# A second pair by plain products, adapter rows in one transfer per slot, and the mixing table kept in memory

## The chip, the cores and the metric

One NeuronCore of a Trainium2 chip runs the whole program. Its engines work side by side, each through its own list of instructions, and wait for each other on semaphores: TensorE (PE; its weight loads are PEld), VectorE (DVE), ScalarE (ACT), GpSimd (POOL) and SyncE (SP), which issues all the transfers here, one after the other. The metric is device time in microseconds of one execution, the lower the better; the median of three runs of the kernel before is 464.67 us (464.26 to 466.12).

## The reference

A conditioning network gives each of 64 batches eight attention weights. With them a 64 x 64 matrix and a bias are mixed per batch, and applied to x along its 64 channels. On the result runs a linear layer of 1024 x 1024, to which batches of some positions add a low-rank adapter. x is added to the end.

```python
h = gelu(cond @ W0 + b0); h = gelu(h @ W1 + b1)
att = softmax(h @ W2 + b2)                         # 64 x 8
agg_w = einsum('bk,koi->boi', att, weight)         # 64 x 64 x 64
agg_b = att @ bias_k                               # 64 x 64
y = einsum('boi,bih->boh', agg_w, x) + agg_b[:, :, None]     # 64 x 64 x 1024
# linear layer with adapters, adapter chosen per batch from start indices
out = einsum('bsd,od->bso', y, ffn_weight) + ffn_bias
out += where(use_lora[b], (y @ A[adapter[b]].T) @ B[adapter[b]].T, 0)
return x + out
```

## The kernel before, in words

The kernel turns the order round: it first multiplies x by the weight (z = x W, with the 48 rows of the three adapters' A behind the 1024 columns), then mixes the rows of z per batch. A tile is two batches (two slots of 64 rows); 32 tiles make 16 pairs, and the pair is the unit of the loops (q = 0 to 15). All products are in fp32r, with each operand split into a high and a low part (hi x hi, hi x lo, lo x hi), so that a chunk of work is 4 chunks of the contraction x 2 parts x 3 = 24 matmuls of 268 columns.

Pair 0 is done by **plain** products (L1120): eight units of 24 matmuls, two tiles x two halves of the contraction x two halves of the columns, summed in `group_a` (tile 0) and `group_x` (tile 1). Pairs 1 to 15 are done by Strassen's scheme in Winograd's form: **seven products** P1, P2, P6, P7, P5, P3, P4 (L1141) of sums of blocks. Its left operands are x blocks and the sums S1 to S4 (`left_sum`, `left_high`, `left_low`), its right operands the weight's blocks B11, B21, B22 and T1 to T4, which are differences of blocks of the raw weight, made on VectorE (`w_sum`) and split (`t_op_high` on ScalarE, L601; `t_op_low` on VectorE, L807). The quadrants of z come from the products through `copy_p1`, `make_c11` to `make_c21` in the slab `u`, and are split into `z_hi` and `z_lo` (`z_high`, `z_low`).

Then each tile is mixed: **mix_p** (L1175) applies the tile's block matrix `blk_f` to the adapter columns and gives `t_parts`; **mix_z** (L1185) runs four matmuls per half tile: three of `blk` x z, and one (L1201) of `t_parts` x `b_sel`, whose 104 rows hold the adapter's B of both slots in three groups (hi, hi, lo), three rows per slot of `ws` (the sums of the weight's rows, by which the mixed bias is multiplied) and two of the bias. `add_x` (L899) adds x from `xo`, and SyncE stores.

The sums of the weight have a path of their own in pair 1: nine loads of `wn_sb` (L392, four places in turn), nine sums on ScalarE (`sum_wn`, L662), `sum_cases` on VectorE, a turn on TensorE (`ws_ps`, L1249), a split (`ws_hi`, L755; `ws_lo`, L1030), three stores to `ws_scratch` (L513) and loads by case into `b_sel` (`fill_ws`, L417). `wn_sb` lies over `xo` and `b_sel`, so these are filled only when the sums are done.

The order is written out by hand on each engine, for pair 1, for a loop over 2 to 14, and for pair 15. SyncE's round in pair q (L545) is: store the second tile of pair q-2, load x of pair q+1, second tile (load `xo`, then `refill`, L532), `blk_f` (L525), first tile's refill, store, `xo`. A refill is, per slot, a read of the slot's case (`value_load`), three transfers of 16 rows from `up_scratch` and one of `ws_scratch`; then one of `tm_scratch` into `t_parts`. The mixing table `mix` (32 tiles x 64 columns on 128 partitions, 1 MB) is made by `mixing` (L1210) and `evict_mix` (L656) during pair 0 and stays in SBUF; `load_blk` (L401) copies from it.

Of the kernel before, what the change touches and what calls it, by code (L numbers as in the profile page):

```python
# [5 lines left out]
BATCH = 64  # L6
# [53 lines left out]
LOW_T = SR  # L60
# [10 lines left out]
UP_DMAS = SLOTS * (GROUPS + 1) + 1  # L71
UP_W = LR * HID // P
BIAS_W = HID // P
FILL_W = RANK * HID // P

CONST_PARTS = {"batch_of_row": TILES, "slots": GROUPS * SLOTS, "parity": SLOTS, "batches": BATCH}
# [11 lines left out]
def adaln_ffn(nc, x, x_t, cond_pack, b2, mixw, bias_k, wa, up_b, b_rows, w_rows, a_rows, starts, consts, out):  # L88
# [7 lines left out]
    up_dram = nc.dram_tensor("up_scratch", [GROUPS, NCASE * RANK, HID], F32, kind="Internal").ap()  # L96
    ws_dram = nc.dram_tensor("ws_scratch", [SUM_ROWS, NCASE, HID], F32, kind="Internal").ap()
    tm_dram = nc.dram_tensor("tm_scratch", [TM_ROWS, BATCH, CHAN], F32, kind="Internal").ap()
    bias_dram = nc.dram_tensor("bias_scratch", [2, HID], F32, kind="Internal").ap()

    ctx = ExitStack()
    with ctx:
# [24 lines left out]

        def op_hi(k):  # L130
# [39 lines left out]
        mix = sb("mix", [P, TILES, CHAN])  # L170
# [57 lines left out]

        x_first_in = [sem(f"x_first_in{k}") for k in range(4)]
# [111 lines left out]
        def all_pairs(engine, body):  # L341

            body(1)
            with engine.Fori(2, LAST) as q:
                body(q)
            body(LAST)

        def prod_by(q, name, part=NPART - 1):

            return q * PRODS + (OPS.index(name) * NPART + part + 1 - PRODS)  # L350

        def sum_by(q, name):
            return q * len(SUMS) + (SUMS.index(name) + 1 - len(SUMS))
# [29 lines left out]
        def _(sp):  # L383
            def load_first(k):
                i, j = FIRST_X[k]
                sp.dma_start(x_half(i, j), x_t[0][:, i, j * XC:(j + 1) * XC]).then_inc(x_first_in[k], 16)
# [19 lines left out]
            def fill_b(j, i):  # L406

                for slot in range(SLOTS):
                    case = sp.value_load(case_i[0:1, bass.ds(j * SLOTS + slot, 1)], min_val=0, max_val=NCASE - 1)
                    for g in range(GROUPS):  # L410
                        lo = g * SR + slot * RANK
                        sp.dma_start(b_sel[lo:lo + RANK, i, :].bitcast(F32),  # L412
                                     up_dram[g, bass.ds(case * RANK, RANK), :]).then_inc(up_in[i], 16)
# [3 lines left out]
            def fill_ws(j, i):  # L417
                for slot in range(SLOTS):
                    case = sp.value_load(case_i[0:1, bass.ds(j * SLOTS + slot, 1)], min_val=0, max_val=NCASE - 1)
# [3 lines left out]

            def fill_up(j, i):
                for slot in range(SLOTS):
                    case = sp.value_load(case_i[0:1, bass.ds(j * SLOTS + slot, 1)], min_val=0, max_val=NCASE - 1)
                    for g in range(GROUPS):
                        lo = g * SR + slot * RANK
                        sp.dma_start(b_sel[lo:lo + RANK, i, :].bitcast(F32),  # L429
                                     up_dram[g, bass.ds(case * RANK, RANK), :]).then_inc(up_in[i], 16)  # L430
                    lo = MISC + slot * SUM_ROWS
# [890 lines left out]
```

## Time and profile before

| | |
|---|---|
| median of three runs | 464.67 us |
| the profiled execution, its own time | 464.47 us |
| its span, first to last instruction | 462.6 us |
| busy: PE, PEld, DVE, ACT | 424.0, 406.6, 329.6, 158.5 us |
| mean granted clock of TensorE | 0.952 |
| moved by transfers | 75.67 MB, mean 164 GB/s |

The profile is one execution on the chip. The span is 1.87 us shorter than that execution's own time. Times in the views count from the span's start. In rows of a timeline stand start, length, engine, line, operation and what is written and read, and in brackets how long the engine had been idle and what ended that. A granted clock of 1.00 is 2.4 GHz, 0.50 is 1.2 GHz. SPq is SyncE's queue; L412, L421 and L429 there are the loads of `b_sel`.

### The profile page before, as it was taken

The page shows a single profiled execution, that of the slowest core. Times are in us where ns is not written, and L with a number is a line of the kernel's source. Part 1 is how long each engine was busy: PE and PEld are TensorE (multiplying, and loading weights), DVE is VectorE, ACT ScalarE, POOL GpSimd, SP SyncE. Part 2 cuts the span into 40 slices and gives each one's busy share as a digit, 9 for nine tenths or more (in the row PEclk, how much of TensorE's full clock was granted, in tenths as well). Part 3 has the DMA queues.
Part 4 walks back from the last instruction along what each step waited for, and adds up shares of the span by engine and source line. Part 5 has one row for each costly group of instructions (what it writes and reads, how often), then busy time and mean ns, then how long its engine had stood idle before and what let it go on. Part 6 is the DMA issues. An engine that isn't in the chain of part 4 may idle for free.

```text
span 462.6 us, 10019 instructions
## 1 busy us (share of the span) xinstructions
PE 424.0 (92%) x3107; PEld 406.6 (88%) x3107; DVE 329.6 (71%) x619; ACT 158.5 (34%) x301; POOL 2.5 (1%) x12
## 2 busy tenths in 40 slices
PE   5999681399999999999999999999999999999982
PEld 5999671299999999999999999999999999999961
DVE  2888960585959597786778686959688686868471
ACT  5697350241414142332324141514233232415020
POOL 2000000000000000000000000000000000000000
PEclk8899795599999999999999999999999999999996
DMA  7985113544564737373636455463737373645244
GB/s 250 317 310 184 45 43 132 175 175 115 166 168 149 200 123 210 102 238 97 228 91 205 127 173 171 162 177 127 215 97 231 113 215 90 235 103 184 72 171 158
DMA packets 34557, 75.67 MB, mean 164 GB/s; under 512 B 13016, under 2 KB 14460, under 8 KB 34544
## 3 DMA queue, kind: packets, MB, share of 16 engines
q1 hardware_dynamic: 34544, 75.51, 52.8%
q8 instruction: 7, 0.11, 0.1%
q14 instruction: 6, 0.05, 0.0%
HBM read 56.71 MB, written 17.72 MB: 161 GB/s over the span
## 4 chain that ended last, share of the span: by engine, by line
PE 80%; DVE 6%; SPq 6%; DMA 4%; issue 2%; ACT 1%; DVEq 0%
PE group_a L1166 35%; PE group_x L1166 26%; PE out_ps L1194 9%; PE out_ps L1201 3%; PE group_a L1137 3%; PE group_x L1137 2%; DMA w_raw<-in_wa 1%; SPq L429 1%; SPq L412 1%; DMA raw<-in_x_t 1%; DVE xs L832 1%; DVE wa_lo L809 1%; DMA blk_f<-mix 1%; ACT wn_sb L668 1%; PE spare_ps L1183 1%
## 5 line engine op out<-in xcount | busy, mean ns | idle before, releaser
L1166 PE MATMUL group_x<-wa_hi,xs 128*128 128x268 f32 x720 | 144.3, 291 | 4.0 <-DVE u L840 3.8
L1166 PE MATMUL group_a<-wa_hi,xs 128*128 128x268 f32 x840 | 141.0, 286 | 0.0
L1166 PEld LDWEIGHTS group_a<-wa_hi,xs 128*128 128x128 f32 x840 | 123.2, 188 | 2.4
L1166 PEld LDWEIGHTS group_x<-wa_hi,xs 128*128 128x128 f32 x720 | 117.0, 191 | 5.2 <-issue 4.6
L1166 PE MATMUL group_a<-wa_lo,xs 128*128 128x268 f32 x600 | 116.4, 288 | 0.0
L1166 PE MATMUL group_x<-wa_lo,xs 128*128 128x268 f32 x360 | 104.1, 289 | 0.0
L1166 PEld LDWEIGHTS group_a<-wa_lo,xs 128*128 128x128 f32 x600 | 91.7, 190 | 1.3
L615 ACT ACTIVATE xs<-raw 128x512 fp32r<-128x512 f32 x90 | 56.0, 625 | 94.6 <-PE group_x L1166 58.0
L618 ACT ACTIVATE z_hi<-u 128x536 fp32r<-128x536 f32 x60 | 38.9, 650 | 114.7 <-PE out_ps L1201 94.4
L1166 PEld LDWEIGHTS group_x<-wa_lo,xs 128*128 128x128 f32 x360 | 68.9, 191 | 0.7
L832 DVE TENSOR_TENSOR xs<-raw,xs 128x512 fp32r<-128x512 f32 x90 | 61.5, 684 | 1.4 <-ACT xs L615 1.4
L902 DVE TENSOR_TENSOR xo<-out_ps,xo 128x512 f32<-128x512 f32 x64 | 43.7, 684 | 10.7 <-PE out_ps L1201 10.5
L1201 PE MATMUL out_ps<-b_sel,t_parts 104*128 104x512 f32 x64 | 27.2, 424 | 19.1 <-DMA b_sel<-ws_scratch 11.5
L874 DVE TENSOR_TENSOR z_lo<-u,z_hi 128x536 fp32r<-128x536 f32 x60 | 42.4, 708 | 0.0
L891 DVE TENSOR_TENSOR blk_lo<-blk_f,blk_hi 128x128 fp32r<-128x128 f32 x32 | 9.1, 286 | 43.2 <-ACT blk_hi L650 43.2
L1201 PEld LDWEIGHTS out_ps<-b_sel,t_parts 104*128 104x128 f32 x64 | 12.8, 200 | 23.7 <-issue 14.2
L1194 PE MATMUL out_ps<-z_hi,blk_hi 128*128 128x512 f32 x64 | 26.7, 417 | 7.4 <-DVE xo L902 7.4
L816 DVE TENSOR_TENSOR s_raw<-raw 128x512 f32<-128x512 f32 x15 | 10.4, 692 | 27.8 <-DMA raw<-in_x_t 27.8
L650 ACT ACTIVATE blk_hi<-blk_f 128x128 fp32r<-128x128 f32 x32 | 9.6, 302 | 53.3 <-DMA blk_f<-mix 53.3
L1194 PE MATMUL out_ps<-z_hi,blk_lo 128*128 128x512 f32 x64 | 26.3, 410 | 0.0
L1194 PE MATMUL out_ps<-z_lo,blk_hi 128*128 128x512 f32 x64 | 26.2, 409 | 0.0
L840 DVE TENSOR_TENSOR u<-group_x,u 128x536 f32<-128x536 f32 x15 | 10.8, 717 | 14.1 <-PE group_x L1166 14.0
(125 smaller groups left out, 408.5 us busy)
## 6 DMA issues: line engine op xcount, KB each, us to landing
xo<-in_x SPq DMA_DIRECT2D x32, 512.0 KB, 4.1
out<-xo SPq DMA_DIRECT2D x30, 512.0 KB, 2.7
b_sel<-up_scratch SPq DMA_DIRECT2D x192, 64.0 KB
raw<-in_x_t SPq DMA_DIRECT2D x34, 256.0 KB, 4.2
raw<-in_x_t SPq DMA_DIRECT2D x15, 512.0 KB, 5.2
w_raw<-in_wa SPq DMA_DIRECT2D x8, 536.0 KB, 7.4
wn_sb<-in_w_rows SPq DMA_DIRECT2D x8, 512.0 KB, 7.3
blk_f<-mix SPq DMA_DIRECT2D x64, 16.0 KB, 2.1
```

The costliest lines, as they stand in the source:

```text
L615: act.activation(xs[:, PLACE[name], 0, :], left_raw(name), ACT.Copy).then_inc(xs_hi_ready[name], 1)
L618: act.activation(quad(z_hi, name), source, ACT.Copy).then_inc(z_hi_ready[name], 1)
L650: act.activation(blk_hi[:, i, :], blk_f[:, i, :], ACT.Copy).then_inc(blk_hi_ready, 1)
L816: dve.tensor_tensor(s1_raw[:], x_half(1, 0), x_half(1, 1), ALU.add).then_inc(s_made, 1)
L832: dve.tensor_tensor(xs[:, place, 1, :], left_raw(name), xs[:, place, 0, :].bitcast(F32), ALU.subtract).then_inc(xs_lo_ready[name], 1)
L840: dve.tensor_tensor(u[:, 1, :, :], acc_x, u[:, 0, :, :], ALU.add).then_inc(c11_made, 1)
L874: dve.tensor_tensor(quad(z_lo, name), source, quad(z_hi, name).bitcast(F32), ALU.subtract).then_inc(z_lo_ready[name], 1)
L902: dve.tensor_tensor(xo[:, i, HALVES[h]], out_ps[h][:], xo[:, i, HALVES[h]], ALU.add).then_inc(half_added, 1)
L1137: mm = pe.matmul(group[:, part, 0:PART], xs[:, place, x_part, own], w_part[:, c, cols], start=(j == 0 and c == 0 and k == 0), stop=(j == 1 ...
L1166: mm = pe.matmul(group[:, part, 0:PART], xs[:, place, x_part, own], w_part[:, c, cols], start=(c == 0 and k == 0), stop=(c == HK - 1 and k ...
L1194: pe.matmul(out_ps[h][:], blk[:, i, :], z[:, i, HALVES[h]], start=k == 0, stop=False)
L1201: pe.matmul(out_ps[h][:], t_parts[0:UP_ROWS, i, :], b_sel[0:UP_ROWS, i, HALVES[h]], start=False, stop=True).then_inc(half_done, 1)
```

## The change

- Pairs 0 and 1 are both done by plain products (`PLAIN_PAIRS = 2`); in pair 1 the halves of the columns come in the other order. Strassen's loops run from pair 2 on. On TensorE `mix_p` of pair 0 stands behind the first unit of pair 1, abc behind the fourth, `ws_ps` behind the sixth, and all four mix_z of pair 0 behind the last.
- The operands T1 to T4, the S of pair 2, the sums `sum_wn(3)` to `sum_wn(8)` and `sum_cases` stand in the list of pair 1 at other places; T2 and T4 no longer swap places with other operands.
- ScalarE copies the four quadrants of pair 1 out of PSUM, C22 into `c22_raw`. This lies over the slab of `mix`, in all pairs.
- So `mix` is stored to `mix_scratch` once it is made, and `load_blk` reads from there, after that store has landed.
- `up_scratch` is laid out by case, so that one transfer of 48 rows takes the place of three of 16 (`fill_ranks`); `t_low` then works on all 96 rows with a mask. The cases of a tile are read ahead of the wait for `half_done`. The rank rows of pair 0 and its `xo` are loaded ahead of the stores to `ws_scratch`.
- In pair 15 `mix_z(14, 1, 1)` stands before P5, and `mix_p` of pair 15 before and between the parts of P4; SyncE refills the last tile before it stores the tile of pair 14 and loads `xo`; VectorE and ScalarE take C22 first.

```diff
+PLAIN_PAIRS = 2
-PLAIN = [(i, j, n) for n in range(2) for j in range(2) for i in range(2)]
+PLAIN = [[(i, j, n) for n in order for j in range(2) for i in range(2)] for order in ((0, 1), (1, 0))]
-    up_dram = nc.dram_tensor("up_scratch", [GROUPS, NCASE * RANK, HID], F32, kind="Internal").ap()
+    up_dram = nc.dram_tensor("up_scratch", [NCASE, GROUPS, RANK * HID], F32, kind="Internal").ap()
+    mix_dram = nc.dram_tensor("mix_scratch", [TILES, P, CHAN], F32, kind="Internal").ap()
+        mix_place = slab("mix_slab", TILES * CHAN * 4)
+        mix = at("mix", [P, TILES, CHAN], mix_place)
+        c22_raw = at("c22_raw", [P, NPART, PART], mix_place)
...
# SyncE
-                    sp.dma_start(blk_f[own, i, own], mix[own, j, :]).then_inc(blk_in[i], 16)
+                    sp.dma_start(blk_f[own, i, own], mix_dram[j][own, :]).then_inc(blk_in[i], 16)
+            def fill_ranks(j, i, cases):
+                for slot, case in enumerate(cases):
+                    sp.dma_start(b_sel[slot * SLOT_ROWS:(slot + 1) * SLOT_ROWS, i, :].bitcast(F32),
+                                 up_dram[bass.ds(case, 1), :, :].rearrange("c g (r o) -> (c g r) o", o=HID)).then_inc(up_in[i], 16)
                 sp.dma_start(t_parts[MISC:BIAS, i, :].bitcast(F32),
                              tm_dram.rearrange("n b c -> n (b c)")[:, bass.ts(j, P)]).then_inc(up_in[i], 16)
...
-            sp.wait_ge(x0_lo, len(FIRST_X))
-            load_raw(1)
-            load_raw12(1)
+            for k in range(len(FIRST_X)):
+                sp.wait_ge(x0_lo, k + 1)
+                load_first(1, k)
...
-                sp.dma_start(rows[RANK * HID:].rearrange("(p f) -> p f", p=P), part[:, 0:UP_W].bitcast(F32)).then_inc(up_out, 16)
+                sp.dma_start(up_dram[1:NCASE, g, :].rearrange("c (p f) -> p c f", p=P),
+                             ranks.rearrange("p (c f) -> p c f", f=CASE_W)).then_inc(up_out, 16)
...
+            sp.wait_ge(mix_ready, OG // 2)
+            sp.dma_start(mix_dram.rearrange("t p o -> p t o"), mix[:]).then_inc(mix_out, 16)
+            for n in range(WN_PLACES, WN_PLACES + 2):
+                load_wn(n)
             sp.wait_ge(blk_cleared, 1)
-            sp.wait_ge(mix_ready, OG // 2)
+            sp.wait_ge(mix_out, 16)
             for i in range(2):
                 load_blk(i, i)
+            for n in range(WN_PLACES + 2, WN + 1):
+                load_wn(n)
...
+            sp.wait_ge(case_ready, 1)
+            cases = [[case_of(i, slot) for slot in range(SLOTS)] for i in range(2)]
+            sp.wait_ge(wn_summed, WN)
             for i in range(2):
                 sp.dma_start(b_sel[BIAS:UP_ROWS, i, :].bitcast(F32), bias_dram).then_inc(bias_in, 16)
-                fill_b(i, i)
+                fill_ranks(i, i, cases[i])
+            sp.wait_ge(wn_summed, WN + 1)
+            for i in range(2):
+                load_x(i, i)
             sp.wait_ge(ws_hi_ready, 1)
...
             for i in range(2):
-                fill_ws(i, i)
+                fill_sums(i, cases[i])
...
             all_pairs(sp, body)
+            refill(LAST, 1)
             store(LAST - 1, 1)
-            second_tile(LAST)
+            reload_x(LAST, 1)
# ScalarE, from the sums of pair 0 on
+            x_first_high(1, 0)
+            t_op_high(T1, 1)
+            sum_wn(3)
+            plain_high("12", acc_a, plain_by(0, 0, 1, 1))
+            x_first_high(1, 1)
+            x_first_high(1, 2)
+            sum_wn(4)
+            plain_high("22", acc_x, plain_by(0, 1, 1, 1))
+            x_first_high(1, 3)
             t_op_high(T2, 3)
...
+            act.wait_ge(plain_done, plain_by(1, 1, 0, 1))
+            t_op_high(T3, 2)
+            sum_wn(5)
+            t_op_high(T4, 4)
+            act.wait_ge(tm_out, 16)
+            act.wait_ge(plain_done, plain_by(1, 0, 1, 1))
+            act.activation(u[:, 0, :, :], acc_a, ACT.Copy).then_inc(c12_made, 1)
+            sum_wn(6)
...
# VectorE
-                low = slice(LOW_T, LOW_T + SR)
-                dve.tensor_tensor(t_parts[low, i, :], tile_ps[i][low, 0:P], t_parts[low, i, :].bitcast(F32),
-                                  ALU.subtract).then_inc(t_lo_ready, 1)
+                ranks = t_parts[0:MISC, i, :]
+                dve.scalar_tensor_tensor(out=ranks, in0=ranks.bitcast(F32), scalar=const["low_rows"][0:MISC, 0:1],
+                                         in1=tile_ps[i][0:MISC, 0:P], op0=ALU.mult, op1=ALU.add).then_inc(t_lo_ready, 1)
...
# TensorE
+            plain(1, 0)
+            for i in (1, 0):
+                mix_p(0, i)
+            for n in range(1, 4):
+                plain(1, n)
+            pe.wait_ge(a_rep_ready, 1)
+            pe.matmul(abc_ps, a_rep[:], ident[0:LR, 0:LR], start=True, stop=True).then_inc(abc_summed, 1)
+            plain(1, 4)
+            plain(1, 5)
+            pe.wait_ge(ws_col_ready, 1)
+            pe.matmul(ws_ps, ws_col[:].rearrange("p c n -> p (c n)"), ident[:], start=True, stop=True).then_inc(ws_turned, 1)
+            plain(1, 6)
+            plain(1, 7)
+            for i in range(2):
+                for h in range(NH):
+                    mix_z(0, i, h)
...
+                mix_z(q - 1, 1, 1)
+                products(q, "P5", "P3")
+                mix_p(q, 1)
+                product(q, "P4", 0)
+                mix_p(q, 0)
+                product(q, "P4", 1)
```

## Rows read from the trace of the kernel before

**Rows 1.** The page's 40 slices: TensorE's busy tenths and granted clock

```profile
PE   5999681399999999999999999999999999999982
...
PEclk8899795599999999999999999999999999999996
```

**Rows 2.** Stages: length, each engine's busy us, granted clock, DMA share, GB/s

```profile
40.80:95.80 55.00, 32.22 (x194) 29.30 (x193) 33.54 (x51) 19.47 (x32) 0.00 (x0) 0.72 0.33 109
95.80:121.30 25.50, 25.32 (x192) 24.41 (x191) 18.57 (x37) 7.94 (x16) 0.00 (x0) 1.00 0.40 128
396.35:421.30 24.95, 24.95 (x191) 24.23 (x190) 19.13 (x38) 7.89 (x17) 0.00 (x0) 1.00 0.53 162
420.80:462.60 41.80, 30.95 (x209) 27.71 (x207) 21.41 (x42) 7.34 (x17) 0.00 (x0) 0.92 0.44 146
```

**Rows 3.** The chain that ended last: start us, us, what

```profile
35.02 2.97 PE group_a L1137 x24
...
424.02 0.22 PE t_ps L1183 x2
...
427.20 0.70 PE out_ps L1194 x3
427.90 0.23 PE out_ps L1201
```

**Rows 4.** Waits of TensorE from 40 to 100: in total, times, longest

```profile
PE out_ps L1201 <- DMA b_sel<-ws_scratch: 11.5, 1, 11.5
PE out_ps L1194 <- DVE xo L902: 7.4, 1, 7.4
PE group_x L1166 <- DVE u L840: 3.8, 1, 3.8
```

**Rows 5.** Timeline of TensorE, pair 1 (start us, us, what)

```profile
54.61 0.56 PE L1166 MATMUL group_x<-wa_hi,xs 128*128 128x268 f32 x1 [3.83 <-DVE u L840]
...
59.87 0.29 PE L1166 MATMUL group_a<-wa_hi,xs 128*128 128x268 f32 x1
```

**Rows 6.** Timeline of SyncE's queue, where it has waited for the mixing table

```profile
30.31 2.47 SPq L404 DMA_DIRECT2D blk_f<-mix  x4
```

**Rows 7.** Stretches of 2 us: DMA share and GB/s are the last two

```profile
10.00:12.00 2.00, 1.68 (x7) 1.71 (x8) 1.89 (x3) 1.98 (x3) 0.00 (x0) 0.50 1.05 425
...
32.00:34.00 2.00, 2.00 (x19) 2.00 (x18) 1.97 (x2) 2.00 (x5) 0.00 (x0) 1.00 0.26 70
```

**Rows 8.** Transfers: packets from 34.2 to 34.5; two issue lines, us to landing

```profile
DMA packets 205, 0.05 MB, mean 175 GB/s; under 512 B 205, under 2 KB 205, under 8 KB 205
...
blk_f<-mix SPq DMA_DIRECT2D x64, 16.0 KB, 2.1
...
tm_scratch<-tm_sb SPq DMA_DIRECT2D x1, 96.0 KB, 3.9
```

**Rows 9.** Groups of instructions: line, engine, shapes, count | busy us, mean ns

```profile
L668 ACT ACTIVATE wn_sb<-wn_sb 128x1024 f32<-128x1024 f32 x8 | 8.4, 1048 | 0.0
...
L603 ACT ACTIVATE wa_hi<-w_raw 128x2144 fp32r<-128x2144 f32 x3 | 6.0, 1992 | 0.5 <-DVE w_raw L805 0.5
...
L809 DVE TENSOR_TENSOR wa_lo<-w_raw,wa_hi 128x2144 fp32r<-128x2144 f32 x2 | 4.8, 2387 | 0.0
```

**Rows 10.** Timeline from 60 to 80, the sums' way to their matmul

```profile
62.54 3.94 SPq L412 DMA_DIRECT2D b_sel<-up_scratch  x6
...
67.02 0.27 DVE L1030 TENSOR_TENSOR ws_lo<-out_ps,ws_hi 32x128 fp32r<-32x128 f32 x1
...
72.17 0.79 SPq L513 DMA_DIRECT2D ws_scratch<-ws_hi  x2
...
78.68 0.77 PE L1201 MATMUL out_ps<-b_sel,t_parts 104*128 104x512 f32 x1 [11.52 <-DMA b_sel<-ws_scratch]
```

**Rows 11.** Timeline of the end

```profile
456.83 0.79 PE L1201 MATMUL out_ps<-b_sel,t_parts 104*128 104x512 f32 x1 [5.73 <-DMA t_parts<-tm_scratch]
...
459.44 0.69 DVE L902 TENSOR_TENSOR xo<-out_ps,xo 128x512 f32<-128x512 f32 x1 [1.01 <-PE out_ps L1201]
```

More of the change, by code:

```diff
@@ L341, in all_pairs @@
         def all_pairs(engine, body):
-            body(1)
-            with engine.Fori(2, LAST) as q:
+            body(PLAIN_PAIRS)
+            with engine.Fori(PLAIN_PAIRS + 1, LAST) as q:
                 body(q)
@@ new lines, in _ @@
+            for n in range(7, WN + 1):
+                sum_wn(n)
+            left_high_first("A11", 0, 0)
+            act.wait_ge(ws_turned, 1)
+            act.activation(ws_hi[:], ws_ps, ACT.Copy).then_inc(ws_hi_ready, 1)
+            left_high_first("S3", 1, 0)
+            act.wait_ge(plain_done, plain_by(1, 0, 1, 0))
+            act.activation(u[:, 1, :, :], acc_a, ACT.Copy).then_inc(c11_made, 1)
+            left_high_first("A12", 0, 1)
+            act.wait_ge(plain_done, plain_by(1, 1, 1, 0))
@@ L982, in _ @@
             w_sum(T2, T2, T1, 2)
[L983 to L986 removed]
+            x_first_low(1, 0)
+            w_sum(T4, T4, T2, 3)
             z_low(0, "12", acc_a)
@@ L997, in _ @@
             t_op_low(T2)
-            left_low(1, "S2")
-            t_op_low(T3)
-            left_low(1, "S3")
+            for i in (1, 0):
+                t_low(0, i)
             for i in range(2):
                 blk_low(0, i)
+            dve.wait_ge(wn_summed, 1)
+            dve.tensor_copy(a_rep[:], a_sum[:, 0:1].to_broadcast([LR, P])).then_inc(a_rep_ready, 1)
+            t_op_low(T3)
+            dve.wait_ge(up_lo_ready, 1)
+            left_sum(PLAIN_PAIRS, "S1")
+            left_sum(PLAIN_PAIRS, "S3")
@@ L1004, in p_12 @@
+            sum_cases()
+            t_op_low(T4)
+            left_low(PLAIN_PAIRS, "A11")
+            left_sum(PLAIN_PAIRS, "S2")
+            dve.wait_ge(ws_hi_ready, 1)
+            dve.tensor_tensor(ws_lo[:], ws_ps, ws_hi[:].bitcast(F32), ALU.subtract).then_inc(ws_lo_ready, 1)
+            left_low(PLAIN_PAIRS, "S3")
             def p_12(q):
                 dve.wait_ge(c12_made, q)
-                p_chain(q, 0, 1, u[:, 0, 1, PART - LR:PART])
+                p_chain(q, 0, 0 if is_pair(q, 1) else 1, u[:, 0, 1, PART - LR:PART])
@@ L1008, in p_22 @@
             def p_22(q):
                 dve.wait_ge(c22_made, q)
-                p_chain(q, 1, 0, u[:, 1, 1, PART - LR:PART])
+                p_chain(q, 1, 1 if is_pair(q, 1) else 0, c22_raw[:, 1, PART - LR:PART])
+            p_12(1)
+            p_22(1)
+            left_low(PLAIN_PAIRS, "A12")
+            left_sum(PLAIN_PAIRS, "S4")
+            for h in range(NH):
+                add_x(0, 0, h)
+            z_low(1, "11", u[:, 1, :, :])
+            left_low(PLAIN_PAIRS, "S2")
+            z_low(1, "12", u[:, 0, :, :])
@@ L1073, in body @@
                 add_x(q - 1, 1, 0)
+                if not more:
+                    add_x(q - 1, 1, 1)
                 make_u4(q)
@@ L1243, in body @@
                 products(q, "P2")
-                if is_pair(q, 1):
-                    pe.wait_ge(a_rep_ready, 1)
-                    pe.matmul(abc_ps, a_rep[:], ident[0:LR, 0:LR], start=True, stop=True).then_inc(abc_summed, 1)
-                    products(q, "P6", "P7", "P5")
-                    pe.wait_ge(ws_col_ready, 1)
-                    pe.matmul(ws_ps, ws_col[:].rearrange("p c n -> p (c n)"), ident[:], start=True, stop=True).then_inc(ws_turned, 1)
-                    products(q, "P3")
-                    for i in range(2):
-                        for h in range(NH):
-                            mix_z(0, i, h)
-                    products(q, "P4")
-                    return
                 mix_z(q - 1, 0, 0)
@@ L1260, in body @@
                 mix_z(q - 1, 1, 0)
[L1261 removed]
+                if not is_pair(q, LAST):
+                    products(q, "P5", "P3", "P4")
+                    mix_z(q - 1, 1, 1)
+                    return
                 mix_z(q - 1, 1, 1)
[L1264 to L1269 removed]
+                products(q, "P5", "P3")
[3 more added lines that the diff above has]
+                product(q, "P4", 1)
+                for i in range(2):
+                    for h in range(NH):
+                        mix_z(q, i, h)
+            all_pairs(pe, body)
 def kernel(**inputs):
```

424 lines of the change are left out of this document (181 added, 243 removed).

## The prediction

> **What bounds the kernel now.** I read the page first [rows 1]: its 40 slices show where TensorE is not full (slices 0, 4 to 7 and the last) and where its clock is low. Then the stages [rows 2]. A middle pair takes 24.95 us and TensorE is busy for all of it, at 2.4 GHz. Such a pair is seven products of 24 matmuls at 2.97 us, four mix_z at 0.70 + 0.23 = 0.93 us and both mix_p at 0.44 us [rows 3]: 7 x 2.97 + 4 x 0.93 + 0.44 = 24.95. Nothing on another engine can shorten that. What can be gained lies in two stretches. From P1 of pair 1 (40.8) to P1 of pair 2 (95.8) it takes 55.0 us, and the granted clock is 0.72. The last pair with its rest takes 41.8 us.
>
> The work in the first stretch is a pair's 24.95 and two small matmuls (abc and ws_ps, 0.35 each), 25.7 us; so 29.3 us are waiting and slow clock. The waits of TensorE there are three, 22.7 us [rows 4]: 3.8 for the weight's split halves (behind VectorE's queue), 11.5 for the sums of the weight in `b_sel`, 7.4 for `add_x`. The other 6.6 us are TensorE at 1.2 GHz: after the wait of 3.8 us the 24 matmuls from 54.61 last until 59.87, 5.3 us and not 2.97 [rows 5].
>
> **The second plain pair.** It is eight units of 2.97 us (the rows of L1137 [rows 3]) where Strassen had seven products. TensorE's work from 40.8 to P1 of pair 2 becomes 8 x 2.97 + 0.44 + 4 x 0.93 + 0.7 = 28.6 us, 3.0 more than before. What it buys is time: T1 to T4, the sums over `w_rows` and the S of pair 2 are now wanted at about 70 and not at 44 to 60. The question is which of the moved chains comes last. I followed three, engine by engine.
>
> **(a) The mixing table through memory.** `mix_p(0)` follows the first unit of pair 1, ready at 43.8. In front of it now stand: the store of `mix` (1 MB in 4096 pieces of 256 B), a wait for its landing, and the load of `blk_f`. SyncE, which waits for the whole table, goes on at 30.3, as before [rows 6]. The transfers queued by then are drained at about 32 (after it their share is 0.26 [rows 7]); the three rank stores, now in 384 pieces each and not 128, add 768 packets, at most 1.1 us by the rate below; I take 0.5. The price of a small piece is in the store of `tm_sb`, 384 pieces of 256 B: 205 packets in 0.3 us, 683 a microsecond, 175 GB/s [rows 8]. 4096 / 683 = 6.0 us, so the data goes out from 32.5 to 38.5. The small store landed 3.9 us after its issue at 32.8, while its 384 packets at that rate are out by about 34.8; so 1.9 us for the landing: 40.4. Bounds: at the 425 GB/s of [rows 7] it would be 2.5 us; if the small store's whole 3.9 us grew with its pieces, 41.6 us. I take 6.0, because the row is the same direction, piece size and queue. Then four loads of `blk_f` (2.47 us to issue [rows 6], 2.1 to land [rows 8]): the second tile's at 44.7. Meanwhile ScalarE stands in `sum_wn(4)`, whose 512 KB queue behind the table; they land at about 40.5, then 1.05 for the sum [rows 9] and some 0.7 each for z_hi, z_low and p_chain give 43.7. So `mix_p(0)` waits 0.9 us; by the bounds 0, or 34 (rival 3).
>
> The Trainium skill ("DMA: Bandwidth & Descriptors", section "Why small descriptors are slow (HBM only)") prices a 256-byte piece at 11 cycles for 8 of payload. By that, an estimate is about 316 GB/s and 3.3 us for the table, and the wait of 0.9 us would go. The row here says 175 GB/s; its "Specifications" section, which wants 512 B for full rate, points the same way as the row.
>
> **(b) Operands.** ScalarE: T3 may start when the second unit is done (47.9), then `sum_wn(5)`, T4 and the copy of C12 (2.0 + 1.05 + 2.0 + 0.65 = 5.7 us [rows 9]): 53.7. The fifth unit, which wants that copy, can start at 0.9 + 43.8 + 0.44 + 3 x 2.97 + 0.35 = 54.4. Cover 0.7 us: no wait, and each microsecond more on ScalarE is one on TensorE. VectorE: from 44.4 three `t_op_low` at 2.39 [rows 9], and some 6 us of small ones (`number_cases`, t_low, blk_low, S1, S3, `sum_cases`): `ws_col` at 58, wanted at 60.3. T operands themselves are wanted at 78. The 3.8 us wait and its slow clock are gone.
>
> **(c) The sums of the weight.** `ws_ps` is turned after the sixth unit, 60.7. Before, from ws_lo's end (67.3) to the matmul that wanted the rows (78.68) were 11.4 us, because SyncE issued twelve rank loads (to 72.1), then three stores, then four loads with a case read ahead of each [rows 10]. Now four rank loads go out before, at 56.5, and the four cases are read at 50 to 53. ws_lo stands behind T4, A11 and S2 on VectorE: 62.0. Three stores 1.3 us and 1.5 landing, then two loads 0.9 and 1.6 landing make 67.3; TensorE is there at 60.7 + 2 x 2.97 + 0.7 = 67.3. But 1 MB of `xo` is now queued just ahead of those stores; at 425 GB/s it takes 2.5 us, over half of it before they come: I add 1.5 us of waiting (bounds 0 and 5.6, the latter if the path keeps its 11.4 us). `add_x` of the first half follows at once, so the 7.4 us go.
>
> P1 of pair 2 starts at 40.8 + 28.6 + 0.9 + 1.5 = 71.8, where it was 95.8: **24.0 us less**.
>
> **Pair 2 and the middle pairs.** In pair 2 SyncE is some 11 us later in its round than in a middle pair, since it begins `blk_f` for pair 1 only after the sums (67.9). The second tile's refill lands at about 86.5, wanted at 86.5. Before, this pair had 0.5 us over 24.95 [rows 2]; I take 0.5 more (bounds 0 and 2.5). From there on TensorE is full, so 13 pairs give nothing. The refill loses four transfers and 2 us of SyncE per tile; `t_low` works on 96 rows, not 32 (0.28 us, VectorE is busy 19.1 of 24.95); `blk_f` comes from memory (64 pieces of 256 B, 2.1 us to land before, with over 1 us of cover before ScalarE and VectorE stand behind it): all 0, and no gain is possible where TensorE never waits.
>
> **The end.** Before, the rest after P4 waits 5.7 us for the second tile's rows, which are loaded only after its store and `xo` [rows 11]. Now that refill stands ahead of the store, `mix_z(14,1,1)` ahead of P5, and mix_p(15) inside P4. Counted from P1: 24.95 + 0.44 + 0.2 = 25.6 at P4's end; last c21 0.6, z21 0.75, z_low 0.8, add_x 0.7 until 28.4; two mix_z, 0.95 each; add_x 0.8; to the end of the span 2.5, as before [rows 11]: 33.6 and not 41.8, **8.2 less**. `xo` of that tile would land at 28.5, wanted at 29.4; the rows at 24.
>
> **Sum.** Own time of the profiled execution 464.47 (span 462.6 and 1.87 around it; the median of the three runs is 464.67): 464.47 - 24.0 - 8.2 + 0.5 = 432.8, say **433**.
>
> **Rivals.** (1) The sums stay last: with the old 11.4 us, TensorE waits 5.6 and not 1.5, and the clock falls as it did after 3.8 us (2.3 for the next unit): 433 + 4.1 + 2.3 = 439. For it: a longer queue of transfers; against: eight fewer issues. (2) The end gives nothing: `xo` or the rows of the last tile are late by the old 5.7: 439. (3) The table is late. If the small store's time grows with its pieces, it lands at 32.5 + 41.6 = 74 and not 40.4, TensorE stands from 43.8 to 78, and with the slow clock after it the time is 433 + 33.6 + 2.3 = **469, slower than before**; it decides from a landing later than about 70. Against it stands the packet row. Half-way, at 12 to 20 us for the store, the wait is 7 to 15 us: 441 to 450. (4) The change doesn't do what it says: the waits of pair 1 come back in pair 2 whole, and the plain pair adds 3.0: 464.5 - 8.2 + 3.0 = 459.
>
> **How the numbers follow.** Forecast 0.60; (1) 0.17; (2) 0.09; (3) half-way 0.08, in full 0.04; (4) 0.02. With no wait at all it is 433 - 0.9 - 1.5 - 1.0 = 429.6, the lower end is 429. The upper end, 446, takes in (1), (2), both together and the shorter half of (3). A measurement can tell about 0.5%, 2.3 us, from no change. Faster 0.95, same 0.01, slower 0.04.
>
> **What will show it.** Right: `mix_p(0)` near 44.7, the wait of the first matmul with `b_sel` under 3 us, P1 of pair 2 near 72, granted clock 1.0 from 16 on, middle pairs of 24.95, 33.6 us from the last P1 to the end. Wrong: a landing of the table after 45; ScalarE idle ahead of `sum_wn(4)`; a wait of the fifth unit; middle pairs over 25.0; a wait for the last tile's `xo`.

## The result, and the profile after

| | before | after |
|---|---|---|
| median, us (lowest to highest, 4 runs each) | 464.47 (463.89 to 466.12) | 434.83 (434.57 to 435.97) |
| ratio, 95% interval | | 0.9352 (0.933 to 0.9373) |
| profiled execution, us (span) | 464.47 (462.6) | 434.7 (433.0) |

The kernel is 6.5% faster. 433 was predicted, in a range of 429 to 446. The page's slices of the changed kernel, to be held against [rows 1]:

```profile
PE   5999998999999999999999999999999999999996
PEclk8899998999999999999999999999999999999999
```

TensorE's hole in slices 4 to 7 is gone but for a dent in slice 6, where the clock dips too. The stages (length, busy us of TensorE, its weight loads, VectorE, ScalarE and GpSimd with their instructions, granted clock, DMA share, GB/s), which answer to [rows 2]; the first is the second plain pair with its mix_z:

```profile
40.50:73.64 33.14, 30.91 (x217) 28.74 (x217) 23.60 (x41) 20.03 (x36) 0.00 (x0) 0.95 0.52 157
73.64:100.03 26.39, 25.36 (x191) 24.30 (x190) 18.88 (x38) 7.93 (x16) 0.00 (x0) 1.00 0.64 201
374.35:399.30 24.95, 24.95 (x190) 24.23 (x189) 18.80 (x38) 7.93 (x16) 0.00 (x0) 1.00 0.55 162
399.30:433.00 33.70, 29.57 (x209) 27.38 (x207) 21.35 (x42) 7.68 (x17) 0.00 (x0) 1.00 0.50 165
```

55.0 us have become 33.1, a middle pair is what it was, and the last pair with its rest takes 33.7 where it took 41.8. Of the waits in [rows 4] one is left, in two pieces of 2.1 and 1.0 us:

```profile
PE out_ps L1228 <- DMA b_sel<-ws_scratch: 3.1, 2, 2.1
```

**The mixing table.** Timeline of the queue of SyncE, of ScalarE and TensorE (start us, us, what; idle time before and what ended it), the packets from 33 to 34, and the table's issue line (KB, us to landing), to be read against [rows 6] and [rows 8]:

```profile
31.54 0.39 SPq L488 DMA_DIRECT2D mix_scratch<-mix  x1
...
38.76 2.45 SPq L411 DMA_DIRECT2D blk_f<-mix_scratch  x4
...
40.57 1.06 ACT L685 ACTIVATE wn_sb<-wn_sb 128x1024 f32<-128x1024 f32 x1 [1.22 <-DMA wn_sb<-in_w_rows]
...
43.69 0.46 PE L1210 MATMUL spare_ps<-blk_f,p_sel 128*96 128x128 f32 x2
...
DMA packets 883, 0.24 MB, mean 241 GB/s; under 512 B 879, under 2 KB 879, under 8 KB 883
...
mix_scratch<-mix SPq DMA_DIRECT2D x1, 1024.0 KB, 7.2
```

The store lands at 38.7, `sum_wn(4)` starts at 40.57, and `mix_p(0)` runs at 43.69, right behind the first unit of pair 1; the list of waits from 30 to 100 has no row for it.

**The sums of the weight.** The same timeline from 59 on, which answers to [rows 10], with the issue line of the last `ws` store, and the stretch behind the wait as a stage:

```profile
59.37 0.84 SPq L431 DMA_DIRECT2D xo<-in_x  x2
...
60.84 0.27 DVE L1044 TENSOR_TENSOR ws_lo<-out_ps,ws_hi 32x128 fp32r<-32x128 f32 x1
...
61.19 0.81 SPq L520 DMA_DIRECT2D ws_scratch<-ws_hi  x2
...
66.71 1.58 SPq L427 DMA_DIRECT2D b_sel<-ws_scratch  x4
...
69.00 0.64 PE L1228 MATMUL out_ps<-b_sel,t_parts 104*128 104x512 f32 x1 [2.11 <-DMA b_sel<-ws_scratch]
69.44 0.63 PE L1221 MATMUL out_ps<-z_hi,blk_hi 128*128 128x512 f32 x1
...
73.17 0.40 PE L1221 MATMUL out_ps<-z_hi,blk_lo 128*128 128x512 f32 x1
...
ws_scratch<-ws_lo SPq DMA_DIRECT2D x1, 16.0 KB, 4.5
...
69.00:72.42 3.42, 3.42 (x8) 2.66 (x9) 1.66 (x3) 0.98 (x2) 0.00 (x0) 0.52 0.09 19
```

The stores go out right behind `ws_lo`, but SyncE goes on only at 66.7, since the last of them takes 4.5 us to land. The matmuls behind the wait take 0.63 us each until 72.4, and then 0.40 again: the granted clock is 0.52 from 69.0 to 72.4, the lower of the two levels (1.2 GHz).

### The profile page after: what moved, and what is told of

The parts are those of the page before. It is cut to its first block, busy times and chain, and to the rows that moved or that the text cites. A ratio compares the mean times of both kernels' runs of the same rounds, so it can differ in the third digit from the quotient of the medians.

```text
span 433.0 us, 9683 instructions
## 1 busy us (share of the span) xinstructions
PE 420.6 (97%) x3131; PEld 405.1 (94%) x3131; DVE 319.8 (74%) x604; ACT 159.7 (37%) x302; POOL 2.5 (1%) x12
## 4 chain that ended last, share of the span: by engine, by line
PE 83%; DMA 9%; DVE 3%; ACT 2%; SPq 2%; issue 1%; DVEq 0%; ACTq 0%
PE group_a L1193 37%; PE group_x L1193 27%; PE out_ps L1221 9%; PE out_ps L1228 3%; DMA wn_sb<-in_w_rows 2%; PE group_a L1166 2%; DMA out<-xo 2%; DMA raw<-in_x_t 2%; PE group_x L1166 1%; DMA w_raw<-in_wa 1%; DMA ws_scratch<-ws_lo 1%; DMA b_sel<-ws_scratch 1%; PE t_ps L1210 1%; PE spare_ps L1210 1%; DVE xo L934 1%
## 5 line engine op out<-in xcount | busy, mean ns | idle before, releaser
L1193 PE MATMUL group_a<-wa_hi,xs 128*128 128x268 f32 x896 | 175.8, 287 | 0.0
L1193 PEld LDWEIGHTS group_a<-wa_hi,xs 128*128 128x128 f32 x896 | 143.4, 188 | 1.9
L1193 PE MATMUL group_x<-wa_hi,xs 128*128 128x268 f32 x672 | 132.5, 287 | 0.0
L1193 PE MATMUL group_a<-wa_lo,xs 128*128 128x268 f32 x448 | 128.2, 286 | 0.0
L1193 PEld LDWEIGHTS group_x<-wa_hi,xs 128*128 128x128 f32 x672 | 107.5, 188 | 0.7
L1193 PE MATMUL group_x<-wa_lo,xs 128*128 128x268 f32 x336 | 96.2, 286 | 0.0
L1193 PEld LDWEIGHTS group_a<-wa_lo,xs 128*128 128x128 f32 x448 | 84.5, 189 | 1.8
L636 ACT ACTIVATE z_hi<-u 128x536 fp32r<-128x536 f32 x45 | 29.3, 654 | 93.2 <-PE out_ps L1228 82.3
L905 DVE TENSOR_TENSOR z_lo<-u,z_hi 128x536 fp32r<-128x536 f32 x45 | 31.9, 708 | 0.7 <-ACT z_hi L636 0.7
L1166 PE MATMUL group_a<-wa_hi,xs 128*128 128x268 f32 x144 | 27.2, 301 | 2.2 <-DVE wa_lo L831 2.2
L1228 PE MATMUL out_ps<-b_sel,t_parts 104*128 104x512 f32 x64 | 25.9, 405 | 3.1 <-DMA b_sel<-ws_scratch 3.1
L1166 PEld LDWEIGHTS group_a<-wa_hi,xs 128*128 128x128 f32 x144 | 23.0, 201 | 2.7 <-issue 2.6
L1166 PE MATMUL group_x<-wa_hi,xs 128*128 128x268 f32 x144 | 25.4, 289 | 0.0
L887 DVE TENSOR_TENSOR u<-group_a,u 128x536 f32<-128x536 f32 x14 | 10.0, 716 | 19.8 <-PE group_a L1193 19.8
```

The costliest lines, as they stand in the source:

```text
L636: act.activation(quad(z_hi, name), source, ACT.Copy).then_inc(z_hi_ready[name], 1)
L887: dve.tensor_tensor(u[:, 0, :, :], acc_a, u[:, 0, :, :], ALU.add).then_inc(u4_made, 1)
L905: dve.tensor_tensor(quad(z_lo, name), source, quad(z_hi, name).bitcast(F32), ALU.subtract).then_inc(z_lo_ready[name], 1)
L1166: mm = pe.matmul(group[:, part, 0:PART], xs[:, place, x_part, own], w_part[:, c, cols], start=(j == 0 and c == 0 and k == 0), stop=(j == 1 ...
L1193: mm = pe.matmul(group[:, part, 0:PART], xs[:, place, x_part, own], w_part[:, c, cols], start=(c == 0 and k == 0), stop=(c == HK - 1 and k ...
L1228: pe.matmul(out_ps[h][:], t_parts[0:UP_ROWS, i, :], b_sel[0:UP_ROWS, i, HALVES[h]], start=False, stop=True).then_inc(half_done, 1)
```

## The experiments

Each is told with its edit and what was expected of it. Medians taken at different times differ by half a microsecond for the same code, so the changed kernel was run again beside the kernels of 3, 6 and 8 (434.31); this is called the repeat below. A statement's line number differs by a line or more from kernel to kernel.

**1. One of the two `xo` loads moved away from the stores of `ws`.**

```diff
             sp.wait_ge(tm_out, 16)
+            sp.wait_ge(wn_summed, WN - 2)
+            load_x(1, 1)
             sp.wait_ge(wn_summed, WN)
...
             sp.wait_ge(wn_summed, WN + 1)
-            for i in range(2):
-                load_x(i, i)
+            load_x(0, 0)
```

> The changed kernel with the first tile-set's xo of the second tile (1 MB in both loads together) moved: SyncE issues the load of the second half ahead of the rank loads and not between them and the stores of ws. In the changed kernel these stores are issued at 61.2 to 62.5, the last one lands 4.5 us after its issue, TensorE waits 2.1 us at 69.0 and then works at half clock until about 72.4. My theory: the landing is late because the two xo loads (59.4) are queued just ahead. Then with one of them gone the landing takes about 2 to 3 us, the wait shrinks to 0.5 us or nothing, the clock stays up, and the time falls by 2 to 4 us: 431 to 433. Rival: the landing of small stores is slow of itself, whatever is queued: wait 2.1, 434.8. Second rival: the clock falls anyway behind the short stops at mix_z; then only the wait goes, about 433.5.

Measured: 433.16 us, ratio to the kernel before 0.9315 (0.9263 to 0.9366), which by itself doesn't part it from the changed kernel. The profiled execution does part the theories. The last store's landing in the chain that ended last, TensorE's timeline, and pair 2 as a stretch:

```profile
61.33 2.42 DMA ws_scratch<-ws_lo
...
66.30 0.39 PE L1229 MATMUL out_ps<-b_sel,t_parts 104*128 104x512 f32 x1
...
69.57 0.29 PE L1194 MATMUL group_a<-wa_hi,xs 128*128 128x268 f32 x1
...
87.06 0.50 PE L1229 MATMUL out_ps<-b_sel,t_parts 104*128 104x512 f32 x1 [2.42 <-DMA b_sel<-ws_scratch]
...
69.57:97.22 27.65, 25.23 (x189) 24.17 (x188) 18.45 (x38) 7.93 (x16) 0.00 (x0) 1.00 0.62 199
```

The landing takes 2.4 us and not 4.5, the wait is gone, the clock stays up, and P1 of pair 2 starts 4.1 us sooner. So the landing was late because of what was queued ahead; runs 2 and 3, which move the same load, have landings of 2.9 and 1.8 us. (The Trainium skill, "DMA: Bandwidth & Descriptors", section "Queues, rings and completion order", says that each of the DMA engines takes a queue's descriptors in order; the 4.5 and 2.4 us agree.) But pair 2 gives 1.3 us back: TensorE came 4 us sooner to the second tile's rows and SyncE only 2.

**2. The same, and the refill of the second tile ahead of its `xo`.**

```diff
             def second_tile(q):
-                reload_x(q, 1)
                 refill(q, 1)
+                reload_x(q, 1)
```

> As the kernel with the earlier xo, and in each second tile's turn SyncE issues the refill of the rows before the xo of that tile, not behind it (xo waits for the store before it). In the changed kernel pair 2 takes 26.39 us, with a wait of 1.03 at 89.74 for the second tile's rows, whose loads are issued at 84.9 behind the xo at 83.1. My theory: with the refill ahead the wait of 1.03 us goes and pair 2 comes to 25.0 to 25.5; together with the earlier xo 430 to 432. Rival: the refill waits for half_done of the same tile anyway and so cannot go earlier: pair 2 stays at 26.4. Second rival: xo is late now and add_x of the second tile waits: middle pairs over 24.95 and the time over 436.

Measured: 432.73 us, 0.9292 (0.9258 to 0.9327). The waits of TensorE from 20 to 110:

```profile
PE group_x L1194 <- DVE u L883: 0.6, 1, 0.6
PE spare_ps L1211 <- DVE p_sel L916: 0.5, 1, 0.5
PE out_ps L1229 <- DMA b_sel<-ws_scratch: 0.4, 1, 0.4
PE group_a L1194 <- DVE u L877: 0.3, 1, 0.3
```

The wait for rows fell from 2.4 to 0.4, and VectorE took its place (0.9): in this pair it waits for `xo` (1.9 us at 81.2) and `raw` (3.4 us at 85.3), which SyncE issues late. Pair 2 takes 26.9 us. So the theory was half right: the wait for rows goes, pair 2 does not come to 25.5. I took from it that all of SyncE's round is late in pair 2, and that moving one step within it hands the lateness on; run 3 tests that.

**3. SyncE's round for pair 1 shortened.** Case numbers are read while SyncE waits for `w_rows`, and the refill of the second tile fills the time in which the first tile's store lands.

```diff
             load_x(1, 1)
+            cases_of_1 = [[case_of(2 + i, slot) for slot in range(SLOTS)] for i in range(2)]
...
-                cases = [case_of(j, slot) for slot in range(SLOTS)]
+                cases = cases_of_1[i] if is_pair(q, 1) else [case_of(j, slot) for slot in range(SLOTS)]
...
                 store(q - 1, 0)
+                if is_pair(q, 1):
+                    refill(q, 1)
                 reload_x(q, 0)
...
                 reload_x(q, 1)
-                refill(q, 1)
+                if not is_pair(q, 1):
+                    refill(q, 1)
```

> The changed kernel with the earlier xo of the second tile, and in pair 2's turn (its operands for pair 1's successor) SyncE's order changed: the four cases of the two tiles are read while it waits for w_rows (at about 51 us), and the refill of the second tile follows the store of the first one, ahead of both xo, the second store and the raw loads. Where the xo alone went earlier, TensorE lost 4.1 us less up to P1 of pair 2 (69.57, not 73.64) but then waited 2.42 us in pair 2 for the second tile's rows (pair 27.65 us); where the refill stood ahead of that tile's xo, that wait was 0.39 but VectorE then held TensorE for 0.9 (pair 26.9). My theory: pair 2 is late because SyncE is, 1.7 us of it per tile in reading the cases; so with them read before, pair 2 takes 25.0 to 25.5 us, and the time is 429 to 431. Rival: VectorE's own work in pair 2 (it waits for raw and xo by turns) is what is late: pair 2 again at 26.5 to 27, the time at 432 to 433.

Measured: 430.3 us (429.82 to 430.61), 0.9264 (0.9246 to 0.9282). The two stretches up to P1 of pair 3:

```profile
39.88:70.59 30.71, 29.41 (x218) 27.59 (x217) 23.45 (x40) 20.04 (x36) 0.00 (x0) 1.00 0.61 187
70.59:95.55 24.96, 24.96 (x189) 24.24 (x188) 19.10 (x39) 7.93 (x16) 0.00 (x0) 1.00 0.66 214
```

Pair 2 is a full pair, and the clock is up throughout. In the first stretch TensorE waits 1.3 us for `p_sel`. The changed kernel as it is, on the same chip:

> The changed kernel as it is, beside the others of this call on one chip: 434 to 435.5, the wait of about 2 us for the sums of the weight and the half clock behind it. If it comes to 433 or less, what the moved xo gained is within what executions differ by.

Measured: 434.31 us (433.88 to 435.17), 0.9358 (0.9339 to 0.9376). The intervals don't touch: the version with the three edits is 4.0 us faster and beats both kernels. Which of the three it needs was not taken apart. This execution of the unchanged code waited 1.3 us for `p_sel` at 44.2, where the one shown above waited none: its first unit began at 39.8 and not 40.5, while the table's chain came no sooner.

**4. The table stays in the core's own memory.** `c22_raw` shares `up_lo`'s place instead.

```diff
-                    sp.dma_start(blk_f[own, i, own], mix_dram[j][own, :]).then_inc(blk_in[i], 16)
+                    sp.dma_start(blk_f[own, i, own], mix[own, j, :]).then_inc(blk_in[i], 16)
...
-            sp.dma_start(mix_dram.rearrange("t p o -> p t o"), mix[:]).then_inc(mix_out, 16)
...
-            sp.wait_ge(mix_out, 16)
```

> The changed kernel with the mixing table left in the core's own memory: blk_f is filled from mix itself in every tile, as in the kernel before; there is no store of the table and no wait for its landing. c22_raw, which shares mix's place in the changed kernel, shares that of up_lo, and the two ones rows lie over ws_hi. All the rest, the second plain pair among it, is unchanged. My theory: the way through memory costs next to nothing, since mix_p(0) comes at 43.69 right behind the first unit of pair 1; p_chain, that it needs, waits for sum_wn(4) at 40.57, whose rows queue behind the table. So mix_p stays at 43.7 and the time at 434 to 435; the rows come a few microseconds sooner, which may pull the sums forward by up to 1 us. Rival: the 1 MB store and its 7.2 us push everything behind it, and without it the time falls by 2 us or more, to 432.5 or below. Rival the other way: loads of blk_f from the core's own memory disturb more than those from the other memory: over 436.

Measured: 434.24 us, 0.9338 (0.9303 to 0.9372): no difference that these runs tell. `blk_f` is issued at 32.3, 6.4 us sooner, and `mix_p(0)` runs at 42.62, right behind a first unit that began at 39.65. In the execution of the changed kernel shown above it ran right behind its first unit too, so there the work ahead of it covers the way through memory; in the repeat it covers it but for 1.3 us.

**5. The table's store made twice.**

```diff
+            sp.dma_start(mix_dram2.rearrange("t p o -> p t o"), mix[:]).then_inc(mix_out, 16)
             sp.dma_start(mix_dram.rearrange("t p o -> p t o"), mix[:]).then_inc(mix_out, 16)
...
-            sp.wait_ge(mix_out, 16)
+            sp.wait_ge(mix_out, 32)
```

> The changed kernel with the store of the mixing table made twice, first to a place that nobody reads: 8192 pieces of 256 B ahead of blk_f and not 4096; the rest is unchanged. In the changed kernel the pieces go at about 865 a microsecond and the table lands 7.2 us after its issue (38.7). My theory: 4.7 us more at that rate, so a landing at 43.4 and blk_f's second tile at about 47.7; sum_wn(4), whose rows queue behind the table, at 45.3, p_chain at 48.4: mix_p(0) waits 4 to 5 us at 43.7, the clock falls behind that wait, and the time rises by 4 to 7.5 us, to 439 to 442. Rival: there are several microseconds of cover behind the table that the trace doesn't show: within 1 us of 434.8. Rival the other way: the landing grows with the number of pieces and not with the rate (7.2 us again): mix_p at 51, 443 or more.

Measured: 441.19 us, 0.9474 (0.9435 to 0.9513). Timeline of SyncE's queue, ScalarE and TensorE:

```profile
43.69 2.45 SPq L412 DMA_DIRECT2D blk_f<-mix_scratch  x4
...
45.59 1.06 ACT L687 ACTIVATE wn_sb<-wn_sb 128x1024 f32<-128x1024 f32 x1 [6.03 <-DMA wn_sb<-in_w_rows]
...
48.69 0.74 PE L1212 MATMUL spare_ps<-blk_f,p_sel 128*96 128x128 f32 x2 [4.91 <-DVE p_sel L917]
```

`blk_f` is issued, once the table has landed, 4.93 us later (43.69 for 38.76), so the second 4096 pieces went at about 830 a microsecond. `p_sel` is 5 us later and the wait 4.9: nothing of it is covered. 6.4 us are lost in the medians (441.19 and 434.83), 7.0 between the two profiled executions. Behind the wait TensorE works at the lower level (granted clock 0.50 from 48.69 to 51.00), and the second unit takes 4.1 us and not 2.97. So a late table does make TensorE stand, as rival (3) of the prediction had it; but the store's time did not grow as 3.9 us for 384 pieces would have it.

**6. The transfers alone.** The kernel before with the rank rows of a slot in one transfer, their cases read ahead, and `t_low` over 96 rows.

```diff
-                    for g in range(GROUPS):
-                        lo = g * SR + slot * RANK
-                        sp.dma_start(b_sel[lo:lo + RANK, i, :].bitcast(F32),
-                                     up_dram[g, bass.ds(case * RANK, RANK), :]).then_inc(up_in[i], 16)
+                    sp.dma_start(b_sel[slot * SLOT_ROWS:(slot + 1) * SLOT_ROWS, i, :].bitcast(F32),
+                                 up_dram[bass.ds(case, 1), :, :].rearrange("c g (r o) -> (c g r) o", o=HID)).then_inc(up_in[i], 16)
...
```

> The kernel before with one part of the change alone: the rank rows of a slot fetched in one transfer (four for two tiles and not twelve), their cases read ahead and kept, the low ranks subtracted over 96 rows; one plain pair, the table in the core's own memory, the old end. In the kernel before the ws stores stood behind the twelve loads (ws_lo done at 67.3, stores from 72.2), and each of the four loads behind them read its case first (4.1 us). My theory: the stores go 4 to 5 us sooner and the rows another 2 us, so the wait of 11.5 us falls to 4 to 5; the waits of 3.8 and 7.4 us and the end stay, since VectorE's queue and SyncE's store order make them: 456 to 459. Rival: the transfers were the whole matter and the second plain pair adds little: under 448. Rival the other way: the rows are late by the time that ws_lo is made, not by SyncE: 463 or more.

Measured: 454.98 us, 0.98 (0.9776 to 0.9823). The longest waits of TensorE from 20 us on (in total, times, longest):

```profile
PE out_ps L1192 <- DMA b_sel<-ws_scratch: 11.5, 2, 7.4
PE out_ps L1185 <- DVE xo L893: 5.7, 1, 5.7
PE group_x L1157 <- DVE u L831: 3.6, 1, 3.6
```

The wait for the sums of the weight fell from 11.5 to 7.4 (the other 4.1 is in the last pair), that for `add_x` from 7.4 to 5.7. 9.4 us are gained (464.36 to 454.98), and the three waits of pair 1 are all still there. The expectation of 456 to 459 was missed, and in its parts too: the wait for the sums fell by less than forecast, while `add_x` and the end, which were to stay, gained as well (the end 1.5 us).

**7. The transfers and the last pair's new order, without the second plain pair.** To the kernel of 6 the changed kernel's last pair is added on all four engines, TensorE's for example:

```diff
-                products(q, "P5", "P3", "P4")
-                mix_z(q - 1, 1, 1)
+                if not is_pair(q, LAST):
+                    products(q, "P5", "P3", "P4")
+                    mix_z(q - 1, 1, 1)
+                    return
+                mix_z(q - 1, 1, 1)
+                products(q, "P5", "P3")
+                mix_p(q, 1)
+                product(q, "P4", 0)
+                mix_p(q, 0)
+                product(q, "P4", 1)
...
```

> The kernel before with everything of the change but the second plain pair and the table in the other memory: the rank rows of a slot in one transfer with their cases read ahead (455.0 us by itself), and the last pair's new order on all four engines (mix_z of the tile before ahead of P5, mix_p around P4's halves, the refill ahead of the store). My theory: the last pair comes to 33.6 to 34 us from its P1 and not 39.8 as with the transfers alone, so 448.5 to 449.5, and the difference to the changed kernel's 434.3, some 14.5 us, is what the second plain pair with the table gives (it removes the waits of 3.6, 7.4 and 5.7 us of pair 1 and their slow clock, and adds a product of 2.97). Rival: without the second pair's own place for C22 the last pair's order can't run ahead: 452 or more, and the plain pair carries less than 18 us only together with it.

Measured: 449.19 us, 0.9665 (0.9632 to 0.9699). From the last P1 (413.7) to the end of the span (447.6) it takes 33.9 us, where the kernel of 6 takes 40.4 (412.9 to 453.3). So the 29.6 us divide, in this order of adding the parts, into 9.4 of the transfers, 5.8 of the last pair's order, and the rest, 14.4 (449.19 - 434.83), of the second plain pair with the table and the new places of the preparations. What these places would give without the plain pair was not run.

**8. The changed kernel with SyncE's old end.**

```diff
             all_pairs(sp, body)
-            refill(LAST, 1)
             store(LAST - 1, 1)
-            reload_x(LAST, 1)
+            second_tile(LAST)
```

> The changed kernel with SyncE's end as in the kernel before: for the last pair the store of the tile before, then xo, then the refill of the rows; the order of TensorE's work in the last pair stays the new one. By my step the old order costs 5.7 us of waiting for the last tile's rows, of the 8.2 us that the end gives, plus slow clock behind it: 440 to 442. Rival: it was the order on TensorE (mix_z ahead of P5, mix_p within P4) that gave the gain, and rows that come late are hidden by it: within 1 us of 434.8. Half-way: rows late by some 3 us, 437 to 438.

Measured: 437.33 us, 0.9434 (0.9405 to 0.9462), 3.0 more than the changed kernel's 434.31 beside it. Timeline of the end:

```profile
419.04 0.43 SPq L527 DMA_DIRECT2D out<-xo  x1
424.15 0.33 SPq L431 DMA_DIRECT2D xo<-in_x  x1
426.02 0.88 SPq L419 DMA_DIRECT2D b_sel<-up_scratch  x2
...
430.24 0.50 PE L1227 MATMUL out_ps<-b_sel,t_parts 104*128 104x512 f32 x1 [1.21 <-DMA b_sel<-ws_scratch]
```

The rows come late by 1.2 us and not by the 5.7 of [rows 11]. The end takes 35.5 us from P1 (399.8 to 435.3) and not 33.7: 1.8 us, the wait and slow clock behind it (granted clock 0.60 from 430.00 to the end). The other 1.4 us by which this profiled execution is longer than the repeat's (the last P1 at 399.8 and not 398.4) lie ahead of the last pair, where nothing was edited; among them is a wait for `h` in the first 8 us, 2.8 us and not 1.2. So the time falls into the range of the half-way rival, but the rows are not late by its 3 us, and what the profile puts down to SyncE's order is 1.8 us. The lateness is small for this reason: with TensorE's new order the store before them is issued 19.3 us after the last P1 (419.0 - 399.8), where it was 25.9 in the kernel before (446.6 - 420.7), and the refill has five transfers and not nine.

## Why the prediction was right, point by point

**(a) The table: right in what hides it, its parts off both ways.** The store was issued at 31.5 and not 30.3; its 4096 pieces went at about 866 a microsecond (222 GB/s, from 33 to 37) and not 683, so it landed at 38.7 and not 40.4. The 683 was a row misread. In the 0.3 us that it was counted in, the 16 engines were busy for 79.9% of the time; in the changed kernel from 33 to 37 they were full (packets, MB, share of 16 engines):

```profile
q1 hardware_dynamic: 205, 0.05, 79.9%
...
q1 hardware_dynamic: 3462, 0.90, 102.8%
```

683 / 0.799 is 855, so the rate of full engines could have been read from the small store. The Trainium skill ("DMA: Bandwidth & Descriptors", section "Why small descriptors are slow (HBM only)"), from which I had estimated 316 GB/s, was too fast by more than a third here.

`mix_p(0)` was to wait 0.9 us. In executions of the changed code it waited 0 and 1.3, and 0.7 in run 8, which starts alike. What ended these waits was not `blk_f`, which the prediction had last (44.7), but its other chain (43.7): the rows of `sum_wn(4)`, queued behind the table, then that sum on ScalarE, `z_hi`, `z_lo` and `p_sel`. So the size was near partly by luck. Run 5 shows that this chain has no cover left, run 4 that the way through memory costs nothing that these runs tell. "ScalarE idle ahead of `sum_wn(4)`" stood among the signs of being wrong and came (1.22 us); the working of (a) has ScalarE stand there until 40.5, so the sign contradicted it.

**(b) Operands: right.** No unit of the second plain pair waited. The copy of C12 was done at 52.8 and its unit started at 53.5, a cover of 0.7 us as forecast. (By the forecast's own terms the second unit is done at 48.1 and not at 47.9, which makes its cover 0.6.)

**(c) The sums of the weight: the path right, one term missing.** The rows were to come at 67.3 + 1.5 = 68.8; the matmul that wants them ran at 69.0. Two errors inside nearly cancelled: `ws_lo` was done at 61.1 and not 62.0, and the queued `xo` cost about 3 us and not 1.5 (the last store took 4.5 us to land where 1.5 stood; with half of the `xo` moved away it took 2.4 us in run 1 and 1.8 in run 3). TensorE was there at 66.9, not 67.3, so it waited 2.1. What the sum left out is the clock behind that wait: eight matmuls took 3.4 us (69.00 to 72.42) instead of 8 x 0.23 = 1.9. I had that price in rival (1), from [rows 5], but not behind a wait of 1.5 us; "granted clock 1.0 from 16 on", a sign of being right, did not come. This is the largest part of the 2.1 us by which this stage (33.1 against 31.0) came out longer; the wait gave 0.6 more than forecast, the wait of `mix_p(0)` 0.9 less, and some 0.9 is spread over the units in small pieces.

**Pair 2: 26.4, forecast 25.95.** The wait is where the prediction had it, at the second tile's rows, 1.0 us. That its cause is SyncE's round is shown by run 3, where that tile's refill is issued at 71.5 and not 84.9 and the pair takes 24.96. The round starts no sooner there (`blk_f` 4.8 us ahead of P1 of pair 2, where the changed kernel has 5.2): it is the order and the early case numbers that help, and not an earlier start.

**Middle pairs: 24.95, as forecast.** TensorE never waits there.

**The end: 33.7, forecast 33.6; its cause only in part.** I gave the wait of 5.7 us to the place of the refill in SyncE's queue. Run 8 puts that back and loses 3.0, of which its profile shows 1.8 in the end; runs 6 and 7 show 1.5 us from the transfers (41.9 to 40.4) and 6.5 from the new order on all engines. So most of it is the order on TensorE and the engines that feed it. That order also removes a wait that the prediction never named, of the kernel before, for the `t_parts` that VectorE makes behind `mix_p`:

```profile
448.76 0.47 PE L1201 MATMUL out_ps<-b_sel,t_parts 104*128 104x512 f32 x1 [1.85 <-DVE t_parts L896]
```

Run 6 still has it (1.85 us), runs 7 and 8 don't. The forecast time came from counting TensorE's own chain from P1, which holds whichever of them brings it; the sentence on the cause was too simple.

**The rivals.** (1) was the nearest to the truth, at half its size: the sums do stay last, with 2.1 us of waiting and 1.5 of slow clock where 5.6 and 2.3 stood. (Its 5.6 is a slip: 62.0 + 11.4 - 67.3 is 6.1, so it would have come to 440.) (2) did not come: at the end TensorE waits 0.8 us for `add_x`, and neither for the last tile's rows nor for its `xo`. (3) came in no execution of the changed kernel; run 5 makes a small version of it. (4), that the waits come back in pair 2, is refuted by the 1.0 us of waiting there, and by run 7 beside the changed kernel: 14.4 us. Without the wait for the sums and its slow clock, and with pair 2 full, run 3 gives 430.3; the prediction's floor with no wait at all was 429.6.

## What to carry to other kernels

When a chain of preparations comes last, doing one more unit by the dearer plain way (3.0 us of TensorE) can buy the time that the chain needs (14.4 us here, net); what decides is whether each moved chain is then done before its new due time, and they have to be followed one by one through their queues. A small transfer on which an engine waits should not be issued behind a large one that nobody needs yet, and here, after each such move, the next thing that was late sat in the same issuing engine's round. Price a wait with and without slow clock behind it (1.5 us here), not by its length alone. Before a rate is read off a row, look at the share of the engines in it.

## What was unexpected of the hardware

The length of TensorE's wait alone does not say whether the clock falls. Behind 2.11 us (the changed kernel, at 69.0) and 1.85 (run 4, at 67.6) it fell at once, from the first matmul on; behind 1.89 in run 5 it fell about a microsecond later, and a stretch of 3.2 us ran at the lower level; behind 2.42 us in run 1 (at 87.06), 1.88 and 1.89 in run 8 (at 69.76 and 90.06), 1.67 and 1.36 in the repeat and 1.57 in run 5 it stayed up. The same matmul behind the wait for the sums, in run 4 and in run 8, and run 5's stretch:

```profile
67.59 0.65 PE L1227 MATMUL out_ps<-b_sel,t_parts 104*128 104x512 f32 x1 [1.85 <-DMA b_sel<-ws_scratch]
...
69.76 0.47 PE L1227 MATMUL out_ps<-b_sel,t_parts 104*128 104x512 f32 x1 [1.88 <-DMA b_sel<-ws_scratch]
...
96.20:99.40 3.20, 3.20 (x17) 3.20 (x16) 1.95 (x4) 0.83 (x2) 0.00 (x0) 0.51 0.22 47
```

What parts these cases stays open: they all stand behind three matmuls of a mix_z, ahead of the one that wants the rows. The Trainium skill ("TensorE: Matmul & The Clock Gate", section "Part 1: The HAM clock gate (the "warmup" mystery)") says that the gate's reckoning runs freely, whatever the kernel does, so that the point of the change varies; these rows fit that, but no run here moved one wait by itself.

The landing of a 16 KB store was 4.5 us with 1 MB of loads issued from 1.8 us before the first of the three stores on, on the same queue (4.1 to 4.5 us in the five profiled executions with this order). With half of these loads, issued 2.2, 2.4 and 2.7 us before that store, it was 2.9, 2.4 and 1.8 us (runs 2, 1 and 3), and 1.5 in the kernel before, where the loads came behind the stores.
